# Layer 0 of a two-layer local-similarity kernel: VectorE adds the ratio in the first block of each tile, and GpSimd splits the rows of five blocks of eight

## The chip, the cores and the metric

The kernel runs on the 8 cores of one Trainium2 chip. Every core works alone on its own slab of the input, and nothing is exchanged between them. The metric is device time in microseconds of the slowest core. The profile is one execution, taken on the slowest core, core 2.

## What is computed

The input `x` is (2, 256, 256, 384) in float32. Two layers are applied, each of them `x = x + conv(gn(x))`. The group norm has 32 groups of 12 channels, without scale or shift. Cut to what matters:

```python
s   = box_sum(x, axis=2, w=5)                      # along W, zero padded
num = box_sum(s * s, axis=3, w=20)                 # along C
d   = box_sum(box_sum(x * x, axis=2, w=5), axis=3, w=20)
denum = d * c1[None, None, :, None]                # c1: how many pixels lie in the window
ratio = nan_to_num(num / denum, nan=1.0)

x = x + L0(_gn(x))
x = x + L1(_gn(x))
```

## The kernel before

**Tiling.** A core has one image of the two and 132 channels of the 384. Its pixels of one image row lie as two halves of 128 partitions. A tile is 16 image rows; 16 tiles make the image, and seven of them fit on chip at a time. A tile is worked off in four blocks of four rows, so a layer has 64 blocks. In layer 0 the blocks are numbered q = 0 to 63, in layer 1 q = 64 to 127, and block q is place q modulo 4 of its tile.

**One block.** TensorE does four sums for each block, by products with band matrices: `t_ps` (squares summed along W, L617), `den_ps` (that sum along C, the denominator, L673), `s_ps` (rows summed along W, L653) and `num_ps` (squares of it summed along C, the numerator, L692). Each of the four has one pair of PSUM banks, with no second one. `den_ps` takes its input in three bf16 parts, top, mid and low, that together carry the float32 value. `s_ps` is either one float32 product of the rows (16 passes for a block) or, where `in_thirds(q)` holds, three bf16 products of the rows' top, mid and low parts (24 passes). Before the change that is each odd block from 5 on in layer 0, and in layer 1 each block but the first five.

What the other engines do for a block:

- ScalarE takes the top part out of `t_ps` (L464), squares the centred rows of a later tile (L454), squares `s_ps` into `sT` (L472), and makes a guess of 1/den as exp(-ln(den)) (Ln at L513, Exp at L519).
- VectorE adds the slab's outer columns to `den_ps` (`whole_den`, L843), cuts the mid part of the next block (`cut_mid`, L858), refines the guess in two steps (`approach`, L805, which writes `den_ps`, and `refine`, L814, which writes `recip`), completes `num_ps` (`whole_num`, L848), and multiplies (`weigh`, L821: num times reciprocal, from PSUM into the SBUF buffer `recip`). The reciprocal comes out negative, so "adding the ratio" is a subtraction. Between these stand `bn_stats` (L729) on the finished tile before, for layer 1's group norm.
- GpSimd cuts the low part of the next block (`cut_low`, L386), the mid and low parts of rows ahead (`cut_rows_mid`, L364, three blocks ahead; `cut_rows_low`, L372, two ahead), and in layer 0 adds the ratio out of `recip` to the rows of the tile (`add_ratio`, L379). GpSimd does not read PSUM here.

In layer 1 the last step is another: VectorE multiplies in place in `num_ps` (`weigh_in_psum`, L829) and subtracts from there out of the rows (`add_from_psum`, L837); GpSimd adds nothing.

**The order.** All queues are written out by hand, one loop over q for each engine, with semaphores between them. VectorE's loop in layer 0 is, for block q:

```python
whole_den(q); cut_mid(q + 1); measure_share(visit, e, False)
approach(q);  refine(q);      whole_num(q)
weigh(q);     measure_share(visit, e, True)
```

`measure_share` issues `bn_stats` by the block's place e = q modulo 4 in its tile: none early and one late at place 0, two early and one late at places 1 to 3, and none in the first tile. From block 52 to 61 one `bn_aggr` more stands at the end of each block. GpSimd's loop is `cut_low(q + 1)`, `cut_rows_low(q + 2)` and `cut_rows_mid(q + 3)` if those blocks are in thirds, and `add_ratio(q)`. TensorE's is `squares_summed(q + 1)` (`t_ps`), `den_summed(q)`, `rows_summed(q + 1)` (`s_ps`), `num_summed(q)`.

Three waits tie the engines to each other. `den_summed(q)` waits for `refined` of block q - 1, as `refine` reads the same banks. `whole_den(q)` waits for `den_done` of block q, ScalarE's Ln for `whole_den`, and `approach` for the Exp. `num_summed(q)` waits in layer 0 for `weighed` of block q - 1, in layer 1 for `rows_out` of block q - 1.

Of the kernel before, what the change touches and what calls it, by code (L numbers as in the profile page):

```python
# [35 lines left out]
OUT = [120, 108]  # L36
# [3 lines left out]
BLOCKS = TILE_ROWS // BLOCK  # L40
# [4 lines left out]
CENTRED_VISITS = 1  # L45
RECIPS = 3
# [3 lines left out]
TINY = 2.0 ** -100  # L50
# [16 lines left out]
def similarity_layers_kernel(nc, x, bands_w, bands_c, shares, out):  # L67
# [28 lines left out]
    with ExitStack() as ctx:  # L96
# [155 lines left out]
        def in_thirds(q):  # L252

            if q < NBLOCK:
                return q % 2 == 1 and q > CENTRED_VISITS * BLOCKS
            return q >= NBLOCK + CENTRED_VISITS * BLOCKS

        def thirds_until(q):
            return sum(in_thirds(p) for p in range(q + 1))
# [26 lines left out]
        with nc.Block() as block:  # L286
# [50 lines left out]
            @block.gpsimd  # L337
            def _(pool):
                def centre(q):
                    layer, rows = place(q)  # L340
                    visit, e = divmod(q, BLOCKS)
                    if q % NBLOCK == 0:
                        pool.wait_ge(mean_ready, layer + 1)
                    if layer == 1:
                        pool.wait_ge(t_summed, 2 * NBLOCK)
                    n = IN[layer]
                    for part in pieces(q, FIRST):
                        segs = slice(part.start * PSEG, part.stop * PSEG)
                        count = segs.stop - segs.start
                        into = square[visit % 2][:, e * BSEG + segs.start:e * BSEG + segs.stop, 0:n]  # L350
                        nc.gpsimd.tensor_tensor(into, rows[:, segs, 0:n],
                                                mean_row[:, 0:n].unsqueeze(1).to_broadcast([P, count, n]),
                                                ALU.subtract).then_inc(rows_centred, 1)

                def cut_rows_mid(q):
                    visit, e = divmod(q, BLOCKS)
                    k = thirds_until(q) - 1
                    n = IN[q // NBLOCK]
                    rows = place(q)[1][:, :, 0:n]
                    if visit % TILES >= SLOTS:  # L360
                        pool.wait_ge(*fetched(visit))
                    if k >= 2:
                        pool.wait_ge(s_summed, split_blocks[k - 2] + 1)
                    nc.gpsimd.tensor_tensor(rows_mid[k % 2][:, :, 0:n], rows, top_half_rows(rows), ALU.subtract  # L364
                                            ).then_inc(rows_mid_cut, 1)

                def cut_rows_low(q):
                    k = thirds_until(q) - 1
                    pool.wait_ge(rows_mid_cut, k + 1)
                    n = IN[q // NBLOCK]  # L370
                    mid_rows = rows_mid[k % 2][:, :, 0:n]
                    nc.gpsimd.tensor_tensor(rows_low[k % 2][:, :, 0:n], mid_rows, top_half_rows(mid_rows), ALU.subtract  # L372
                                            ).then_inc(rows_low_cut, 1)

                def add_ratio(q):
                    rows = place(q)[1][:, :, 0:OUT[0]]
                    ratio = out_view(recip[q % RECIPS], 0).rearrange("p (s c) -> p s c", c=OUT[0])
                    pool.wait_ge(weighed, q + 1)
                    nc.gpsimd.tensor_tensor(rows, rows, ratio, ALU.subtract).then_inc(rows_out, 1)  # L379

                def cut_low(q):
                    n = IN[q // NBLOCK]
                    for part in pieces(q, ENDS):
                        bank = slice(part.start * BANK, part.stop * BANK)
                        pool.wait_ge(mid_cut, counted_half(q, ENDS, part.stop - 1))
                        nc.gpsimd.tensor_tensor(low[q % 2][0:n, bank], mid[q % 2][0:n, bank],  # L386
                                                top_half(mid[q % 2][0:n, :])[:, bank], ALU.subtract
                                                ).then_inc(low_cut, 1)

                for layer in range(LAYERS):  # L390
                    start, end = layer * NBLOCK, (layer + 1) * NBLOCK
                    centre(start)
                    centre(start + 1)
                    cut_low(start)
                    centre(start + 2)
                    for q in range(start, end):
                        if q + 1 < end:
                            cut_low(q + 1)
                        if q + 3 < start + CENTRED_VISITS * BLOCKS:
                            centre(q + 3)  # L400
                        if q + 2 < end and in_thirds(q + 2):
                            cut_rows_low(q + 2)
                        if q + 3 < end and in_thirds(q + 3):
                            cut_rows_mid(q + 3)
                        if layer == 0:
                            add_ratio(q)

            @block.scalar
# [145 lines left out]
            def _(pe):  # L554
# [123 lines left out]
                def num_summed(q):  # L678

                    layer = q // NBLOCK  # L680
                    n, m, at = IN[layer], OUT[layer], OUT[0] * layer
                    pe.wait_ge(s_taken, q + 1)
                    if q == 0:
                        pe.wait_ge(extra_taken, 3)
                    elif layer == 0:
                        pe.wait_ge(weighed, q)
                    else:
                        pe.wait_ge(rows_out, q)
                    for b in range(2):
                        for s in range(PSEG):  # L690
                            pixels = slice(b * BANK + s * P, b * BANK + (s + 1) * P)
                            last = nc.tensor.matmul(num_ps[:, b * BANK + s * m:b * BANK + (s + 1) * m],  # L692
                                                    sT[q % 2][0:n, pixels], band_c[0:n, at:at + m],
                                                    start=(s == 0), stop=(s == PSEG - 1), skip_group_check=True)
                    last.then_inc(num_done, 1)
# [17 lines left out]
            def _(dve):  # L713
# [109 lines left out]

                def weigh_in_psum(q, part):

                    sums = both_banks(num_ps, 1)[:, part, :]
                    dve.wait_ge(num_done, q + 1)
                    dve.wait_ge(refined, q + (part.stop if q in LAST else 1))
                    nc.vector.scalar_tensor_tensor(sums, sums, TINY, out_halves(recip[q % RECIPS], 1)[:, part, :],  # L829
                                                   ALU.add, ALU.mult).then_inc(weighed, 1)  # L830

                def add_from_psum(q, part):

                    rows = place(q)[1].rearrange("p (b s) c -> p b s c", b=2)[:, part, :, 0:OUT[1]]
                    ratio = both_banks(num_ps, 1).rearrange("p b (s c) -> p b s c", c=OUT[1])[:, part, :, :]
                    dve.wait_ge(weighed, q + (part.stop if q in LAST else 1))
                    nc.vector.tensor_tensor(rows, rows, ratio, ALU.subtract).then_inc(rows_out, 1)  # L837

# [58 lines left out]
                for layer in range(LAYERS):  # L897
# [9 lines left out]
                    for q in range(start, end):  # L907
                        visit, e = divmod(q, BLOCKS)
                        if layer == 0:
                            whole_den(q)  # L910
                        if q + 1 < end:
                            cut_mid(q + 1)
                        if layer == 0:
                            measure_share(visit, e, False)
                        approach(q)
                        refine(q)
                        if layer == 0:
                            whole_num(q)
                        if layer == 0:
                            weigh(q)  # L920
                        else:
                            for part in pieces(q, LAST):
                                weigh_in_psum(q, part)
                                add_from_psum(q, part)
                        if layer == 0:
                            measure_share(visit, e, True)
                            k = q - BLOCKS * (EARLY[1] + 1)
                            if 0 <= k < GROUPS - 1:
                                if k == 0:
                                    dve.wait_ge(tile_measured, TILES + EARLY[1])  # L930
                                join_early(1, range(k, k + 1))
# [62 lines left out]
```

## Time and profile before

| | |
|---|---|
| median of 3 runs | 966.06 us (965.64 to 966.37) |
| the profiled execution's own time | 966.43 us |
| its span, first to last instruction | 964.6 us |
| TensorE matmul, weight loads | 835.2 us, 819.2 us busy |
| VectorE | 841.9 us busy |
| ScalarE, GpSimd | 730.4 us, 722.3 us busy |
| layer 0's blocks | from 131.6 us (block 0) to 545.5 us (block 63) |

The shares of busy time are averages over four stages: the loading and measuring of the input (to about 115 us, in which TensorE does nothing), layer 0, the statistics between the layers (about 545 to 570 us), and layer 1. Only layer 0 is touched by the change. So the first view to take is the busy time by stretch, inside layer 0, and then the chain of work and the order of single instructions there. Where a span of an instruction overlaps with the next on the same engine, the distance from start to start is what one costs.

### The profile page before, as it was taken

The page shows a single profiled execution, that of the slowest core. Times are in us where ns is not written, and L with a number is a line of the kernel's source. Part 1 is how long each engine was busy: PE and PEld are TensorE (multiplying, and loading weights), DVE is VectorE, ACT ScalarE, POOL GpSimd, SP SyncE. Part 2 cuts the span into 40 slices and gives each one's busy share as a digit, 9 for nine tenths or more (in the row PEclk, how much of TensorE's full clock was granted, in tenths as well). Part 3 has the DMA queues.
Part 4 walks back from the last instruction along what each step waited for, and adds up shares of the span by engine and source line. Part 5 has one row for each costly group of instructions (what it writes and reads, how often), then busy time and mean ns, then how long its engine had stood idle before and what let it go on. Part 6 is the DMA issues. An engine that isn't in the chain of part 4 may idle for free.

```text
span 964.6 us, 24165 instructions; the slowest of 8 cores (961.3 to 964.6 us)
## 1 busy us (share of the span) xinstructions
PE 835.2 (87%) x9986; PEld 819.2 (85%) x9986; DVE 841.9 (87%) x1149; ACT 730.4 (76%) x1252; POOL 722.3 (75%) x389
## 2 busy tenths in 40 slices
PE   0000399999999999999999889999999999999997
PEld 0000289999999999999999769999999999999997
DVE  4878877999999999999999958888888888888888
ACT  0000089888889888988886369999999999999985
POOL 0000168999999999999988557888888888888884
PEclk9999999999999999999999999999999999999999
DMA  9999402244445555200000002554545454222224
GB/s 292 341 335 338 159 2 91 68 169 158 160 171 181 182 181 181 91 2 2 2 2 2 1 1 91 180 180 173 178 173 180 171 180 172 86 86 85 86 81 170
DMA packets 9901, 129.86 MB, mean 135 GB/s; under 512 B 1216, under 2 KB 1472, under 8 KB 2240
## 3 DMA queue, kind: packets, MB, share of 16 engines
q1 hardware_dynamic: 9792, 128.31, 38.4%
q8 instruction: 80, 1.31, 0.6%
q14 instruction: 29, 0.24, 0.1%
HBM read 74.24 MB, written 54.07 MB: 133 GB/s over the span
## 4 chain that ended last, share of the span: by engine, by line
PE 75%; DVE 10%; DMA 10%; ACT 3%; issue 1%; SPq 1%; ACTq 0%; DVEq 0%
PE t_ps L617 21%; PE num_ps L692 21%; PE s_ps L653 17%; PE den_ps L673 14%; DMA tile<-x_dram 6%; DMA band_c<-bands_c_dram 4%; DVE stats L729 3%; DVE den_ps L805 2%; DVE shared L814 2%; DVE shared L821 1%; DVE mid L858 1%; ACT shared L513 1%; PE num_ps L563 1%; ACT shared L519 1%; ACT square L454 1%
## 5 line engine op out<-in xcount | busy, mean ns | idle before, releaser
L386 POOL TENSOR_TENSOR low<-mid 128x1024 bf16<-128x1024 f32 (+3 forms) x131 | 242.8, 1854 | 63.7 <-DVE mid L858 63.7
L617 PE MATMUL t_ps<-band_w,square 128*128 128x130 f32 (+1 forms) x2048 | 252.3, 276 | 2.4 <-DVE mid L858 1.6
L692 PE MATMUL num_ps<-band_c,sT 128*128 128x120 f32 (+1 forms) x2048 | 253.2, 277 | 1.0 <-DVE tile L837 1.0
L617 PEld LDWEIGHTS t_ps<-band_w,square 128*128 128x128 f32 (+1 forms) x2048 | 238.8, 187 | 3.7 <-DVE mid L858 1.8
L692 PEld LDWEIGHTS num_ps<-band_c,sT 128*128 128x128 f32 (+1 forms) x2048 | 239.0, 192 | 1.2 <-issue 1.2
L464 ACT ACTIVATE top<-t_ps,rvar_col 128x512 bf16<-128x512 f32 (+1 forms) x256 | 172.8, 688 | 41.1 <-PE t_ps L617 27.5
L729 DVE BATCH_NORM_STATS2 stats<-tile 128x6 f32<-128x384 f32 (+3 forms) x357 | 166.7, 523 | 24.9 <-DMA tile<-x_dram 24.9
L805 DVE SCALAR_TENSOR_TENSOR den_ps<-den_ps,shared 128x960 f32<-128x960 f32 (+1 forms) x129 | 143.1, 1109 | 48.7 <-ACT shared L519 48.4
L379 POOL TENSOR_TENSOR tile<-tile,shared 128x960 f32<-128x960 f32 x64 | 142.8, 2231 | 43.8 <-DVE shared L821 43.8
L858 DVE SCALAR_TENSOR_TENSOR mid<-t_ps,rvar_col,top 128x1024 f32<-128x1024 f32 (+3 forms) x131 | 164.0, 1254 | 11.3 <-ACT top L464 6.7
L513 ACT ACTIVATE shared<-den_ps 128x480 f32<-128x480 f32 (+1 forms) x254 | 131.4, 551 | 55.3 <-DVE den_ps L843 54.6
L454 ACT ACTIVATE square<-tile,mean_row 128x384 f32<-128x384 f32 (+1 forms) x315 | 169.5, 604 | 0.0
L673 PE MATMUL den_ps<-band_b,top 128*128 128x120 bf16 (+1 forms) x1024 | 163.2, 214 | 5.3 <-DVE shared L814 4.8
L372 POOL TENSOR_TENSOR rows_low<-rows_mid 128x960 bf16<-128x960 f32 (+1 forms) x90 | 164.1, 1823 | 0.0
L364 POOL TENSOR_TENSOR rows_mid<-tile 128x960 f32<-128x960 f32 (+1 forms) x90 | 164.0, 1823 | 0.0
L673 PE MATMUL den_ps<-band_b,low 128*128 128x120 bf16 (+1 forms) x1024 | 162.9, 214 | 0.0
L673 PE MATMUL den_ps<-band_b,mid 128*128 128x120 bf16 (+1 forms) x1024 | 162.9, 214 | 0.0
L472 ACT ACTIVATE sT<-s_ps,less_col,rstd_col 128x1024 f32<-128x1024 f32 (+1 forms) x128 | 153.1, 1196 | 0.0
L814 DVE SCALAR_TENSOR_TENSOR shared<-den_ps,shared 128x960 f32<-128x960 f32 (+1 forms) x129 | 141.8, 1100 | 4.3
L519 ACT ACTIVATE shared<-shared 128x480 f32<-128x480 f32 (+1 forms) x254 | 133.8, 581 | 0.0
L653 PE MATMUL s_ps<-band_wb,tile 128*128 128x130 bf16 x720 | 127.4, 220 | 0.0
L653 PE MATMUL s_ps<-band_wb,rows_low 128*128 128x130 bf16 x720 | 127.2, 219 | 0.0
(71 smaller groups left out, 1116.7 us busy)
## 6 DMA issues: line engine op xcount, KB each, us to landing
tile<-x_dram SPq DMA_DIRECT2D x24, 2112.0 KB, 26.1
out_dram<-tile SPq DMA_DIRECT2D x15, 2112.0 KB, 7.8
first_layer_out<-tile SPq DMA_DIRECT2D x9, 2112.0 KB, 14.7
tile<-first_layer_out SPq DMA_DIRECT2D x9, 2112.0 KB, 9.8
tile<-x_dram SPq DMA_DIRECT2D x2, 1056.0 KB, 38.3
out_dram<-tile SPq DMA_DIRECT2D x3, 528.0 KB, 2.7
out_dram<-tile SPq DMA_DIRECT2D x2, 264.0 KB, 2.0
band_w<-bands_w_dram SPq DMA_DIRECT2D x1, 512.0 KB, 38.1
```

Source lines behind the costliest of these rows:

```text
L364: nc.gpsimd.tensor_tensor(rows_mid[k % 2][:, :, 0:n], rows, top_half_rows(rows), ALU.subtract).then_inc(rows_mid_cut, 1)
L372: nc.gpsimd.tensor_tensor(rows_low[k % 2][:, :, 0:n], mid_rows, top_half_rows(mid_rows), ALU.subtract).then_inc(rows_low_cut, 1)
L386: nc.gpsimd.tensor_tensor(low[q % 2][0:n, bank], mid[q % 2][0:n, bank], top_half(mid[q % 2][0:n, :])[:, bank], ALU.subtract).then_inc(low_ ...
L454: nc.scalar.activation(square[visit % 2][:, :, c], rows[:, :, c], ACT.Square, scale=-1.0, bias=mean_row[:, CG * k:CG * k + 1]).then_inc(ti ...
L464: nc.scalar.activation(top[q % 2][0:n, bank], t_ps[0:n, bank], ACT.Copy, scale=rvar_col[0:n, :]).then_inc(t_taken, 1)
L617: last = nc.tensor.matmul(t_ps[0:n, into:into + WN], square[visit % 2][:, e * BSEG + (2 * b + r) * HALVES + j, 0:n], band_w[:, 1, j, at:at ...
L653: last = nc.tensor.matmul(s_ps[0:height, into:into + WN], part, band, start=(r == 0 and j == 0 and i == 0), stop=(r == 1 and j == HALVES - ...
L673: last = nc.tensor.matmul(den_ps[:, b * BANK + s * m:b * BANK + (s + 1) * m], part, band_b[0:n, at:at + m], start=(s == 0 and i == 0), sto ...
L692: last = nc.tensor.matmul(num_ps[:, b * BANK + s * m:b * BANK + (s + 1) * m], sT[q % 2][0:n, pixels], band_c[0:n, at:at + m], start=(s == ...
L729: last = nc.vector.bn_stats(stats[:, k, column * 6:(column + 1) * 6], tile[:, :, CG * k:CG * (k + 1)])
L805: nc.vector.scalar_tensor_tensor(sums, sums, TINY, guess, ALU.add, ALU.mult).then_inc(near_done, 1)
L858: nc.vector.scalar_tensor_tensor(mid[q % 2][0:n, bank], t_ps[0:n, bank], rvar_col[0:n, :], top[q % 2][0:n, bank], ALU.mult, ALU.subtract). ...
```

## The change

In layer 0, in the first block of each tile (q modulo 4 is 0, 16 blocks), VectorE does what it does in layer 1: it multiplies in place in `num_ps` and subtracts from there out of the rows. GpSimd's `add_ratio` is left out in these blocks. The subtraction waits for `rows_out` to have reached q, that is, for GpSimd's `add_ratio` of block q - 1. TensorE's `num_summed(q)` waits for `rows_out` where VectorE adds in block q - 1. And beside the odd blocks, the blocks with q modulo 8 equal to 2 are summed in thirds (10, 18, 26, 34, 42, 50 and 58, seven blocks), for which GpSimd makes the mid and low rows.

```diff
         def in_thirds(q):

             if q < NBLOCK:
-                return q % 2 == 1 and q > CENTRED_VISITS * BLOCKS
+                return (q % 2 == 1 or q % 8 == 2) and q > CENTRED_VISITS * BLOCKS
             return q >= NBLOCK + CENTRED_VISITS * BLOCKS
+
+        def vector_adds(q):
+
+            return q >= NBLOCK or q % BLOCKS == 0
...
-                        if layer == 0:
+                        if not vector_adds(q):
                             add_ratio(q)
...
                     if q == 0:
                         pe.wait_ge(extra_taken, 3)
-                    elif layer == 0:
+                    elif vector_adds(q - 1):
+                        pe.wait_ge(rows_out, q)
+                    else:
                         pe.wait_ge(weighed, q)
-                    else:
-                        pe.wait_ge(rows_out, q)
...
                 def weigh_in_psum(q, part):

-                    sums = both_banks(num_ps, 1)[:, part, :]
+                    layer = q // NBLOCK
+                    sums = both_banks(num_ps, layer)[:, part, :]
+                    if layer == 0:
+                        dve.wait_ge(num_whole, q + 1)
                     dve.wait_ge(num_done, q + 1)
...
                 def add_from_psum(q, part):

-                    rows = place(q)[1].rearrange("p (b s) c -> p b s c", b=2)[:, part, :, 0:OUT[1]]
...
+                    layer = q // NBLOCK
+                    rows = place(q)[1].rearrange("p (b s) c -> p b s c", b=2)[:, part, :, 0:OUT[layer]]
...
+                    if q < NBLOCK and q > 0:
+                        dve.wait_ge(rows_out, q)
                     dve.wait_ge(weighed, q + (part.stop if q in LAST else 1))
...
-                        if layer == 0:
+                        if not vector_adds(q):
                             weigh(q)
                         else:
                             for part in pieces(q, LAST):
```

The queue of VectorE in block 4, the first of the second tile, up to the first instruction of block 5, before:

```order
L843 TENSOR_TENSOR den_ps<-den_ps,extra_addden 128x2x4x2 [waits den_done]
L858 SCALAR_TENSOR_TENSOR mid<-t_ps,rvar_col,top 128x1024 [waits t_taken,den_done]
L805 SCALAR_TENSOR_TENSOR den_ps<-den_ps,shared 128x2x480 [waits recip_done]
L814 SCALAR_TENSOR_TENSOR shared<-den_ps,shared 128x960 [waits near_done]
L848 TENSOR_TENSOR num_ps<-num_ps,extra_addnum 128x2x4x2 [waits num_done]
L821 SCALAR_TENSOR_TENSOR shared<-num_ps,shared 128x960 [waits refined,num_whole]
L729 BN_STATS stats<-tile 128x6 [waits rows_out]
L843 TENSOR_TENSOR den_ps<-den_ps,extra_addden 128x2x4x2 [waits den_done]
```

And now, where the program's lines are up to ten further down:

```order
L853 TENSOR_TENSOR den_ps<-den_ps,extra_addden 128x2x4x2 [waits den_done]
L868 SCALAR_TENSOR_TENSOR mid<-t_ps,rvar_col,top 128x1024 [waits t_taken,den_done]
L809 SCALAR_TENSOR_TENSOR den_ps<-den_ps,shared 128x2x480 [waits recip_done]
L818 SCALAR_TENSOR_TENSOR shared<-den_ps,shared 128x960 [waits near_done]
L858 TENSOR_TENSOR num_ps<-num_ps,extra_addnum 128x2x4x2 [waits num_done]
L836 SCALAR_TENSOR_TENSOR num_ps<-num_ps,shared 128x2x480 [waits refined,num_done,num_whole]
L847 TENSOR_TENSOR tile<-tile,num_ps 128x8x120 [waits weighed,rows_out]
L733 BN_STATS stats<-tile 128x6 [waits rows_out]
L853 TENSOR_TENSOR den_ps<-den_ps,extra_addden 128x2x4x2 [waits den_done]
```

One instruction of 960 elements is added, behind the multiplication and ahead of the late `bn_stats` and of the next block's first instruction. Nothing ahead of the multiplication has moved.

GpSimd's queue in the loop's rounds q = 6, 7 and 8 (the number behind `rows_mid`, `rows_low` and `tile` is that of the buffer), before:

```order
L386 TENSOR_TENSOR low1<-mid1 128x1024 [waits mid_cut]
L364 TENSOR_TENSOR rows_mid0<-tile6 128x1024 [waits s_summed]
L379 TENSOR_TENSOR tile0<-tile0,shared 128x8x120 [waits weighed]
L386 TENSOR_TENSOR low0<-mid0 128x1024 [waits mid_cut]
L372 TENSOR_TENSOR rows_low0<-rows_mid0 128x1024 [waits rows_mid_cut]
L379 TENSOR_TENSOR tile0<-tile0,shared 128x8x120 [waits weighed]
L386 TENSOR_TENSOR low1<-mid1 128x1024 [waits mid_cut]
L364 TENSOR_TENSOR rows_mid1<-tile6 128x1024 [waits s_summed]
L379 TENSOR_TENSOR tile6<-tile6,shared 128x8x120 [waits weighed]
```

And now:

```order
L390 TENSOR_TENSOR low1<-mid1 128x1024 [waits mid_cut]
L368 TENSOR_TENSOR rows_mid0<-tile6 128x1024 [waits s_summed]
L383 TENSOR_TENSOR tile0<-tile0,shared 128x8x120 [waits weighed]
L390 TENSOR_TENSOR low0<-mid0 128x1024 [waits mid_cut]
L376 TENSOR_TENSOR rows_low0<-rows_mid0 128x1024 [waits rows_mid_cut]
L368 TENSOR_TENSOR rows_mid1<-tile6 128x1024 [waits s_summed]
L383 TENSOR_TENSOR tile0<-tile0,shared 128x8x120 [waits weighed]
L390 TENSOR_TENSOR low1<-mid1 128x1024 [waits mid_cut]
L376 TENSOR_TENSOR rows_low1<-rows_mid1 128x1024 [waits rows_mid_cut]
L368 TENSOR_TENSOR rows_mid0<-tile6 128x1024 [waits s_summed]
```

Round 7 has one instruction more, the mid rows of block 10 ahead of the addition of block 7, and round 8 has the low rows of block 10 in place of its addition.

## Rows read from the trace of the kernel before

**Rows 1.** Busy time in two stretches of layer 0: length, PE, PEld, DVE, ACT, POOL, PEclk, DMA.

```profile
160.00:470.00 310.00, 310.00 (x3646) 309.38 (x3644) 289.24 (x407) 273.54 (x468) 284.61 (x145) 1.00 0.38 127
470.00:530.00 60.00, 59.35 (x696) 58.57 (x694) 56.47 (x86) 47.37 (x80) 53.57 (x28) 1.00 0.01 2
```

**Rows 2.** The chain that ended last, blocks 28 to 30: start us, us, what.

```profile
313.60 1.26 PE den_ps L673 x24
314.86 1.36 PE s_ps L653 x24
...
319.85 1.26 PE den_ps L673 x24
321.11 1.84 PE s_ps L653 x16
...
326.53 1.26 PE den_ps L673 x24
```

**Rows 3.** Timeline of VectorE, blocks 28, 29 and the start of 30: start us, us.

```profile
314.90 0.18 DVE L843 TENSOR_TENSOR den_ps<-den_ps,extra_addden 128x16 f32<-128x16 f32 x1 [0.29 <-PE den_ps L673]
...
317.16 1.17 DVE L805 SCALAR_TENSOR_TENSOR den_ps<-den_ps,shared 128x960 f32<-128x960 f32 x1 [0.89 <-ACT shared L519]
318.36 1.16 DVE L814 SCALAR_TENSOR_TENSOR shared<-den_ps,shared 128x960 f32<-128x960 f32 x1
...
319.64 1.16 DVE L821 SCALAR_TENSOR_TENSOR shared<-num_ps,shared 128x960 f32<-128x960 f32 x1
320.72 0.55 DVE L729 BATCH_NORM_STATS2 stats<-tile 128x6 f32<-128x384 f32 x1
321.18 0.17 DVE L843 TENSOR_TENSOR den_ps<-den_ps,extra_addden 128x16 f32<-128x16 f32 x1
...
324.63 1.16 DVE L814 SCALAR_TENSOR_TENSOR shared<-den_ps,shared 128x960 f32<-128x960 f32 x1
...
327.83 0.18 DVE L843 TENSOR_TENSOR den_ps<-den_ps,extra_addden 128x16 f32<-128x16 f32 x1 [0.29 <-PE den_ps L673]
```

**Rows 4.** Timeline of ScalarE, Ln and Exp of block 28.

```profile
315.12 1.03 ACT L513 ACTIVATE shared<-den_ps 128x480 f32<-128x480 f32 x2 [0.79 <-DVE den_ps L843]
316.03 1.09 ACT L519 ACTIVATE shared<-shared 128x480 f32<-128x480 f32 x2
```

**Rows 5.** Timeline of VectorE in layer 1, one block.

```profile
702.22 1.07 DVE L805 SCALAR_TENSOR_TENSOR den_ps<-den_ps,shared 128x864 f32<-128x864 f32 x1 [0.51 <-ACT shared L519]
...
704.48 1.07 DVE L829 SCALAR_TENSOR_TENSOR num_ps<-num_ps,shared 128x864 f32<-128x864 f32 x1
705.59 1.06 DVE L837 TENSOR_TENSOR tile<-tile,num_ps 128x864 f32<-128x864 f32 x1
706.56 1.28 DVE L858 SCALAR_TENSOR_TENSOR mid<-t_ps,rvar_col,top 120x1024 f32<-120x1024 f32 x1
```

**Rows 6.** Timeline of VectorE, first instruction of blocks 52 and 61.

```profile
470.05 0.18 DVE L843 TENSOR_TENSOR den_ps<-den_ps,extra_addden 128x16 f32<-128x16 f32 x1 [0.29 <-PE den_ps L673]
...
529.88 0.16 DVE L843 TENSOR_TENSOR den_ps<-den_ps,extra_addden 128x16 f32<-128x16 f32 x1
```

**Rows 7.** Timeline of VectorE, start of block 1.

```profile
138.25 0.18 DVE L843 TENSOR_TENSOR den_ps<-den_ps,extra_addden 128x16 f32<-128x16 f32 x1 [0.77 <-PE den_ps L673]
```

**Rows 8.** Timeline of ScalarE, Ln of block 1.

```profile
138.98 1.04 ACT L513 ACTIVATE shared<-den_ps 128x480 f32<-128x480 f32 x2
```

**Rows 9.** Timeline of GpSimd, blocks 27 and 28.

```profile
314.22 2.24 POOL L379 TENSOR_TENSOR tile<-tile,shared 128x960 f32<-128x960 f32 x1 [0.34 <-DVE shared L821]
316.42 1.89 POOL L386 TENSOR_TENSOR low<-mid 128x1024 bf16<-128x1024 f32 x1
318.27 1.89 POOL L364 TENSOR_TENSOR rows_mid<-tile 128x1024 f32<-128x1024 f32 x1
320.88 2.23 POOL L379 TENSOR_TENSOR tile<-tile,shared 128x960 f32<-128x960 f32 x1 [0.71 <-DVE shared L821]
```

More of the change, by code:

```diff
@@ L824, in weigh_in_psum @@
                 def weigh_in_psum(q, part):
-                    sums = both_banks(num_ps, 1)[:, part, :]
+                    layer = q // NBLOCK
+                    sums = both_banks(num_ps, layer)[:, part, :]
+                    if layer == 0:
+                        dve.wait_ge(num_whole, q + 1)
                     dve.wait_ge(num_done, q + 1)
                     dve.wait_ge(refined, q + (part.stop if q in LAST else 1))
-                    nc.vector.scalar_tensor_tensor(sums, sums, TINY, out_halves(recip[q % RECIPS], 1)[:, part, :],
+                    nc.vector.scalar_tensor_tensor(sums, sums, TINY, out_halves(recip[q % RECIPS], layer)[:, part, :],
                                                    ALU.add, ALU.mult).then_inc(weighed, 1)
                 def add_from_psum(q, part):
-                    rows = place(q)[1].rearrange("p (b s) c -> p b s c", b=2)[:, part, :, 0:OUT[1]]
-                    ratio = both_banks(num_ps, 1).rearrange("p b (s c) -> p b s c", c=OUT[1])[:, part, :, :]
+                    layer = q // NBLOCK
+                    rows = place(q)[1].rearrange("p (b s) c -> p b s c", b=2)[:, part, :, 0:OUT[layer]]
+                    ratio = both_banks(num_ps, layer).rearrange("p b (s c) -> p b s c", c=OUT[layer])[:, part, :, :]
+                    if q < NBLOCK and q > 0:
+                        dve.wait_ge(rows_out, q)
                     dve.wait_ge(weighed, q + (part.stop if q in LAST else 1))
```

## The prediction

> **What bounds the kernel now.** The change touches layer 0 alone, so I read the busy time by stretch inside layer 0 first. There the reader should see two stretches, not one [rows 1]. From 160 to 470 us TensorE's weight loads are busy 309.38 of 310 us, at the full granted clock, while VectorE is busy 93% and GpSimd 92%. From 470 us on TensorE is no longer full (58.57 of 60 us).
>
> Next comes the chain of work. Between blocks 28 and 30 it is TensorE alone, without a gap [rows 2]: the denominator sum of block 28 starts at 313.60, of block 29 at 319.85, of block 30 at 326.53. So a block whose successor is summed in thirds takes 6.25 us, and one whose successor is summed in float32 takes 6.68 us. A float32 block summed in thirds instead would save TensorE 0.43 us.
>
> But a full TensorE does not say how far behind the others are. For that I lay VectorE's timeline beside the chain [rows 3]. I call the first VectorE instruction of a block (L843, when its denominator is there) W. W of blocks 28, 29 and 30 is at 314.90, 321.18 and 327.83: 6.28 and 6.65 us, and this pair repeats over the tiles, so that a tile takes 2 x 12.93 = 25.86 us. Two things are to be seen between W of blocks 28 and 29. The idle time of the first block of a tile, 0.89 us, lies ahead of the approach at 317.16: it waits for ScalarE's Exp, which ends at 317.12 and began only after W, as the Ln did [rows 3, 4]. And from 317.16 on nothing is idle: refine at 318.36, multiplication at 319.64, late statistics at 320.72, and 0.46 us after that W of block 29, with no wait at all.
>
> There is a ring as well. From W to the end of refine it is 318.36 + 1.16 - 314.90 = 4.62 us; the next denominator sum starts 0.33 us after that (319.85), and W follows its start by 1.30 us (314.90 - 313.60): 6.25 us together, just what TensorE needs for a block before one in thirds [rows 2, 3]. The only spare is ahead of block 30: refine of block 29 ends at 324.63 + 1.16 = 325.79, and the sum starts at 326.53, 0.74 us later instead of 0.33. So the float32 block leaves the ring 0.41 us of room, and a block in thirds leaves none.
>
> **The change, part by part.**
>
> *The addition on VectorE.* The instruction itself is not in layer 0's trace, but layer 1 has its kin with 864 elements [rows 5]: multiplication in PSUM at 704.48, subtraction at 705.59, the next instruction at 706.56, that is 1.11 and 0.97 us. From 864 to 960 elements the approach grows from 1.07 to 1.17 us [rows 3, 5], so 0.10 us go on each: 1.21 + 1.07 = 2.28 us. The multiplication now takes 1.08 us to the next start (320.72 - 319.64). VectorE gets 1.20 us more in the first block of a tile. The bounds: at least 1.00 us (the 0.97 of the smaller tile), at most 1.33 us (the 0.13 us by which a dependent start follows later, added to 1.20). I take 1.20, as its row is the same instruction.
>
> No cover is there for it. It stands behind the idle 0.89 us, not in it, and between it and W of the next block VectorE is already full. So W to W of that block becomes 6.28 + 1.20 = 7.48 us. What is queued behind it: the late statistics and W of the next block, for which the Ln, the Exp, the approach and refine of that block wait, and for refine the sum after it.
>
> In the three other blocks of the tile nothing gives much back. Block at place 1: refine of it now ends 1.20 us later; where its successor is in float32 the room is 0.41 us and TensorE stops for 0.79; where it is in thirds TensorE arrives 0.43 us earlier and stops for 1.20. Either way W to W is VectorE's own work of that block. That is 6.65 less the idle 0.29, or 6.36 us, and 0.09 less where the next instruction is ready in time (0.46 us after the statistics' start, as in block 28, rather than its whole 0.55): 6.27. Place 2 keeps 6.28. Place 3, ahead of a float32 block, keeps TensorE's 6.65. The tile takes 7.48 + 6.27 + 6.28 + 6.65 = 26.68 us instead of 25.86: **0.82 us more**, in tiles of both kinds.
>
> *The seven blocks in thirds.* They save TensorE 7 x 0.43 = 3.0 us where TensorE decides. Each of them (10, 18 and so on) stands at place 2, right where TensorE would wait for the refine that the addition has delayed. I count nothing for them; the cover is the 1.20 us stop, and the saving shortens no tile.
>
> *Blocks 4 to 48.* The first blocks of 12 tiles lie in the stretch that TensorE fills: 12 x 0.82 = 9.8 us.
>
> *Blocks 52, 56 and 60.* From W of block 52 at 470.05 to W of block 61 at 529.88 are nine blocks of 6.65 us each, whatever their successor [rows 6]: there VectorE has one instruction more per block and decides already. Nothing is to spare, and the full price falls: 3 x 1.20 = 3.6 us.
>
> *Block 0.* Before, W of block 1 (138.25) waited 0.77 us for TensorE [rows 7], so the addition delays it by 0.43, to 138.68. ScalarE's Ln, which needs it, started only at 138.98, after a row of ScalarE work without a gap [rows 8]. Nothing.
>
> *GpSimd.* Its instructions cost 2.20 us for an addition and 1.85 for a cut, from start to start [rows 9]. In eight blocks it had eight additions and 16 cuts, 47.2 us; now it has six and 18, 46.5 us. What changes is where they stand. An addition starts 5.98 us after its block's W (320.88 - 314.90). After that of block 6 GpSimd is free 8.18 us after W of block 6, or 1.90 us after W of block 7. Three cuts and the addition of block 7 follow: it is free 9.65 us after W of block 7, or 3.0 us after W of block 8. The low part of block 9 is then ready at 4.9, where TensorE takes it at 4.95 at the earliest (319.85 - 314.90), and the low rows of block 10 at 6.7, where TensorE would take them at 6.2. But W of block 9 now comes at 7.48 and refine of block 9 at 12.1, and TensorE, even 0.5 us late here, is back ahead of it at 6.7 + 6.25 - 1.26 = 11.7 (a block before one in thirds, less its denominator sum) [rows 2]. It costs nothing as long as VectorE is the later one.
>
> *The new waits.* VectorE's addition in block 8 needs GpSimd's of block 7, done 3.0 us after W; it is due at 4.74 + 1.21 = 5.95. TensorE's numerator sum of the next block needs the addition, done at 7.1; it starts at the end of the row sums, at 4.95 + 1.26 + 1.36 = 7.6 at the earliest. Both are met.
>
> *Sum.* 9.8 + 3.6 = 13.4 us. The profiled execution took 966.43 us (span 964.6), 0.4 us over the median of 966.06. 966.43 + 13.4 = 979.8, against the median **979.5 us**. By the bounds of the addition, 1.00 and 1.33 us, the sum is 12 x 0.62 + 3.0 = 10.4 or 12 x 0.95 + 4.0 = 15.4: 976.5 to 981.5.
>
> **The rivals.**
>
> *TensorE decides, and gets shorter.* The weight loads are busy 99.8% [rows 1]. If the addition found cover after all (in the 0.29 us idle ahead of every other W, and by ScalarE running ahead), only TensorE's saving would show: 966.06 - 3.0 = **963.1 us**. It decides if VectorE's addition costs less than about 0.4 us to W of the next block. Against it speaks that W of block 29 follows the late statistics without a wait. The Trainium skill, page "Perfetto Trace Analysis", section "Identifying the Most-Contended Engine", says to judge TensorE by the busy share of its weight loads and to work on the most contended engine first; by that rule this change, which takes work from TensorE, is the right one and the time would be this rival's. The share agrees; the ring says that the share is not all. Chance 0.08.
>
> *GpSimd's four in a row.* If the addition is covered but the low part of block 9 and the low rows of block 10 come late by 0.2 and 0.5 us, these 0.7 us take back the 0.43 us of each of seven blocks: 966.06 + 7 x 0.27 = 968, or less: no change. Chance 0.06.
>
> *Float32 blocks catch up.* If the late W at place 1 were made good while TensorE does its longer block at place 3, only VectorE's own sum would count: 7.48 + 3 x 6.27 = 26.29, 0.43 a tile, 12 x 0.43 + 3.6 = 8.8: 974.9 us. Against it: a stopped TensorE has no work in hand, its 6.65 us follow the stop. Chance 0.12.
>
> *No room at all.* If each addition costs its 1.20 us in full (the 0.41 us of room is not there): 15 x 1.20 = 18: 984.1 us. Chance 0.08.
>
> **How the numbers follow.** The forecast has the remaining 0.66. The range reaches over the three slower cases with the bounds of the addition, 973 to 985; outside are the first two rivals and little more. A measurement of this kernel tells 0.2%, 1.9 us, from no change. Faster is the first rival, 0.08; same the second, 0.06; slower the rest, 0.86.
>
> **What would show it.** In the changed profile W to W of a tile's first block should be about 7.5 us, with the idle 0.9 us still ahead of the approach and the addition at 1.15 us behind the multiplication; TensorE should wait for refine once a tile, about 0.8 or 1.2 us ahead of the sum at place 2; tiles should take 26.7 us; GpSimd's mean share should fall. The forecast is wrong if W of place 1 is not late, or if TensorE's weight loads stay at 99.8%.

## The result, and the profile after

The changed kernel takes 979.92 us (median of 4 runs, 979.58 to 981.01), the kernel before 966.21 us (median of 4). The ratio is 1.0139, with a 95% interval of 1.0127 to 1.0151: slower by 13.7 us. Times of runs are medians of all their executions, while the ratios leave out a few executions that took 2 to 5% longer, with a lower granted clock on one die or both. The profile of after is of core 5, the slowest there, and that of before of core 2. So the two are compared by distances inside layer 0, not by absolute times.

Busy time by stretch, the changed kernel, the same columns as in [rows 1] (the stretches end 10 us later):

```profile
160.00:480.00 320.00, 312.16 (x3703) 307.44 (x3701) 302.14 (x420) 270.76 (x468) 280.65 (x145) 1.00 0.37 123
480.00:540.00 60.00, 57.06 (x674) 55.96 (x672) 56.12 (x83) 46.40 (x79) 51.13 (x27) 1.00 0.01 2
```

TensorE's weight loads fell from 99.8% to 96.1% of the long stretch, and VectorE rose from 93% to 94.4%. No engine reads as full there any more. Who decides is to be seen in the chain of work, here from block 24 (place 0 of its tile, whose block 26 is in thirds) to block 28:

```profile
293.63 0.19 DVE den_ps L853
293.85 1.03 ACT shared L517 x2
...
295.89 1.18 DVE den_ps L809
297.10 1.16 DVE shared L818
298.25 0.10 DVE num_ps L858
298.39 1.18 DVE num_ps L836
...
299.66 0.60 DVE tile L847
300.73 0.55 DVE stats L733
...
304.64 1.17 DVE shared L818
305.86 1.44 PE den_ps L677 x24
307.29 1.36 PE s_ps L657 x24
```

In [rows 2] this was TensorE alone. Now it leaves TensorE at W of the first block, waits for ScalarE's Ln and Exp, and runs through VectorE, with the new addition (L847) in it, until refine of block 25 lets TensorE on at 305.86.

VectorE in blocks 28 and 29, which answers to [rows 3]:

```profile
320.28 0.18 DVE L853 TENSOR_TENSOR den_ps<-den_ps,extra_addden 128x16 f32<-128x16 f32 x1 [0.19 <-PE den_ps L677]
...
322.55 1.17 DVE L809 SCALAR_TENSOR_TENSOR den_ps<-den_ps,shared 128x960 f32<-128x960 f32 x1 [0.89 <-ACT shared L523]
323.75 1.16 DVE L818 SCALAR_TENSOR_TENSOR shared<-den_ps,shared 128x960 f32<-128x960 f32 x1
...
325.04 1.17 DVE L836 SCALAR_TENSOR_TENSOR num_ps<-num_ps,shared 128x960 f32<-128x960 f32 x1
326.31 1.15 DVE L847 TENSOR_TENSOR tile<-tile,num_ps 128x960 f32<-128x960 f32 x1
327.38 0.56 DVE L733 BATCH_NORM_STATS2 stats<-tile 128x6 f32<-128x384 f32 x1
327.85 0.17 DVE L853 TENSOR_TENSOR den_ps<-den_ps,extra_addden 128x16 f32<-128x16 f32 x1
```

The idle 0.89 us still lies ahead of the approach. The multiplication and the addition take 1.27 + 1.07 us where the multiplication alone took 1.08, and W of block 29 follows 7.57 us after W of block 28, instead of 6.28.

What TensorE then waits for is in its weight loads. In the tile of block 24 (block 26 in thirds), and in that of block 28 (block 30 in float32):

```profile
298.73 0.10 PEld L677 LDWEIGHTS den_ps<-band_b,top 128*128 128x128 bf16 x1 [0.34 <-issue]
300.54 0.10 PEld L657 LDWEIGHTS s_ps<-band_wb,tile 128*128 128x128 bf16 x1 [0.53 <-issue]
...
305.86 0.10 PEld L677 LDWEIGHTS den_ps<-band_b,top 128*128 128x128 bf16 x1 [0.33 <-DVE shared L818]
...
332.50 0.10 PEld L677 LDWEIGHTS den_ps<-band_b,top 128*128 128x128 bf16 x1 [0.79 <-DVE shared L818]
```

In the float32 tile TensorE stops once, for refine, 0.79 us. In the other it stops three times, 0.34 + 0.53 + 0.33 = 1.20 us in all. The first two are put down to "issue" in the weight loads. For the first, the matmuls' own row names GpSimd:

```profile
298.76 0.21 PE L677 MATMUL den_ps<-band_b,top 128*128 128x120 bf16 x1 [0.18 <-POOL low L390]
```

And both stops end just behind GpSimd's instructions:

```profile
296.72 1.90 POOL L390 TENSOR_TENSOR low<-mid 128x1024 bf16<-128x1024 f32 x1
298.57 1.90 POOL L376 TENSOR_TENSOR rows_low<-rows_mid 128x1024 bf16<-128x1024 f32 x1
300.42 1.90 POOL L368 TENSOR_TENSOR rows_mid<-tile 128x1024 f32<-128x1024 f32 x1
```

The low part of block 25 (L390), which the denominator sum reads, is ready at 298.62, and the low rows of block 26 (L376), which the row sum reads, at 300.47, 0.11 and 0.07 us before TensorE goes on.

The starts of VectorE's first instruction give one table for all kernels of this study: W to W, for places 0 to 3, in the tile whose place 2 is in thirds (blocks 24 to 27) and in the next, repeated to within a few hundredths from block 8 to 39 except where the text says so:

| kernel | tile of block 24 | next tile | both |
|---|---|---|---|
| before | 6.28, 6.65, 6.28, 6.65 | 6.28, 6.65, 6.28, 6.65 | 51.72 |
| changed | 7.57, 6.27, 6.27, 6.54 | 7.57, 6.27, 6.27, 6.54 | 53.30 |
| addition only | 7.57, 6.27, 6.27, 6.54 | 7.57, 6.26, 6.27, 6.54 | 53.29 |
| thirds only | 6.49, 7.75, 6.80, 6.68 | 6.28, 6.65, 6.28, 6.65 | 53.58 |
| changed, no addition | 6.50, 6.80, 6.28, 6.65 | 6.30, 6.63, 6.28, 6.64 | 52.08 |
| changed, half the addition | 7.06, 6.32, 6.29, 6.64 | 7.07, 6.27, 6.27, 6.54 | 52.46 |

From W of block 4 to W of block 52 before took 310.30 us and after 319.83, 9.53 more. From W of block 52 to W of block 63 it is 75.45 and 79.12, 3.67 more. From W of block 0 to W of block 4 it is 28.18 and 28.19.

### The profile page after: what moved, and what is told of

It is laid out like the page before. It is cut to its first block, busy times and chain, and to the rows that moved or that the text cites. A ratio compares the mean times of both kernels' runs of the same rounds, so it can differ in the third digit from the quotient of the medians.

```text
span 978.0 us, 24317 instructions; the slowest of 8 cores (974.6 to 978.0 us)
## 1 busy us (share of the span) xinstructions
PE 837.2 (86%) x10042; PEld 816.3 (83%) x10042; DVE 859.4 (88%) x1165; ACT 727.5 (74%) x1252; POOL 712.9 (73%) x387
## 4 chain that ended last, share of the span: by engine, by line
PE 57%; DVE 25%; DMA 9%; ACT 5%; issue 3%; SPq 1%; DVEq 0%; ACTq 0%
PE t_ps L621 16%; PE num_ps L696 16%; PE s_ps L657 12%; PE den_ps L677 12%; DMA tile<-x_dram 6%; DVE stats L733 5%; DVE den_ps L809 5%; DVE shared L818 5%; DMA band_c<-bands_c_dram 4%; DVE mid L868 3%; ACT shared L517 2%; DVE num_ps L836 2%; DVE shared L825 2%; ACT shared L523 1%; DVE tile L847 1%
## 5 line engine op out<-in xcount | busy, mean ns | idle before, releaser
L390 POOL TENSOR_TENSOR low<-mid 128x1024 bf16<-128x1024 f32 (+3 forms) x131 | 242.8, 1854 | 96.7 <-DVE mid L868 95.7
L468 ACT ACTIVATE top<-t_ps,rvar_col 128x512 bf16<-128x512 f32 (+1 forms) x256 | 169.8, 689 | 36.4 <-PE t_ps L621 25.1
L368 POOL TENSOR_TENSOR rows_mid<-tile 128x960 f32<-128x960 f32 (+1 forms) x97 | 177.4, 1829 | 0.0
L376 POOL TENSOR_TENSOR rows_low<-rows_mid 128x960 bf16<-128x960 f32 (+1 forms) x97 | 177.3, 1828 | 0.0
L657 PE MATMUL s_ps<-band_wb,tile 128*128 128x130 bf16 x776 | 137.3, 220 | 2.7 <-issue 2.7
L657 PE MATMUL s_ps<-band_wb,rows_low 128*128 128x130 bf16 x776 | 137.0, 219 | 0.0
L657 PE MATMUL s_ps<-band_wb,rows_mid 128*128 128x130 bf16 x776 | 137.0, 219 | 0.0
```

The source lines that it names most:

```text
L468: nc.scalar.activation(top[q % 2][0:n, bank], t_ps[0:n, bank], ACT.Copy, scale=rvar_col[0:n, :]).then_inc(t_taken, 1)
L657: last = nc.tensor.matmul(s_ps[0:height, into:into + WN], part, band, start=(r == 0 and j == 0 and i == 0), stop=(r == 1 and j == HALVES - ...
```

## The experiments

The theories. *Ring*: the addition delays W of the next block, and everything from the Ln to TensorE's next denominator sum behind it, by its time on VectorE's queue. *GpSimd*: the cuts that moved are late for TensorE, and that is the loss.

**The addition alone.** `in_thirds` as before.

```diff
-                return (q % 2 == 1 or q % 8 == 2) and q > CENTRED_VISITS * BLOCKS
+                return q % 2 == 1 and q > CENTRED_VISITS * BLOCKS
```

> The addition on VectorE alone; the seven blocks stay in float32. Ring theory (the addition makes the next block's start on VectorE late, TensorE then waits for refine): the first block of a tile still takes 7.57 us on VectorE and a tile 26.65 us, whether block 2 of eight is in thirds or not, so 979 to 981 us, as the whole change. GpSimd theory (the lost time comes from the cuts that were moved, which are late for TensorE): no cut has moved here, so 966 us. If the thirds did give TensorE their 3.0 us under the loss: 983 us.

978.59 us, ratio 1.0131 (1.0116 to 1.0146), 0.4 us below the expected 979 to 981. The table shows layer 0 unchanged to 0.01 us in two tiles, and W of block 0 to W of block 63 is 427.28 us here and 427.14 in the whole change. So the addition makes the whole loss, and the seven blocks in thirds neither add to it nor give anything back. The 1.3 us between the medians lie outside layer 0's blocks: in the two profiles 0.3 us ahead of W of block 0 and 1.2 us behind W of block 63. They are not explained.

**The thirds alone.** The kernel before with the new `in_thirds`.

> The seven blocks in thirds alone; GpSimd keeps all additions. Ring theory: the first block of a tile is back at 6.28 us on VectorE; what is left is GpSimd, which has eight additions and 18 cuts, 50.9 us, in eight blocks of 51.3 us, and stands late after the rounds 7 and 8: the low part of block 10 of each eight comes about 1.4 us late, so 0 to 1.5 us more for each of seven blocks, 966 to 976 us, with TensorE waiting for GpSimd and not for refine. If TensorE alone counted: 963 us.

976.87 us, ratio 1.0110 (1.0093 to 1.0127), just above what was expected. The stops of TensorE around block 26:

```profile
297.91 0.10 PEld L673 LDWEIGHTS den_ps<-band_b,top 128*128 128x128 bf16 x1 [0.24 <-issue]
299.72 0.10 PEld L653 LDWEIGHTS s_ps<-band_wb,tile 128*128 128x128 bf16 x1 [0.52 <-issue]
...
305.66 0.10 PEld L673 LDWEIGHTS den_ps<-band_b,top 128*128 128x128 bf16 x1 [0.95 <-issue]
307.47 0.10 PEld L653 LDWEIGHTS s_ps<-band_wb,tile 128*128 128x128 bf16 x1 [0.53 <-issue]
```

0.24 + 0.52 + 0.95 + 0.53 = 2.24 us, less the 0.43 that the block in thirds saves: 1.81, where the table says 53.58 - 51.72 = 1.86. Each of the four ends 0.07 to 0.12 us behind one of GpSimd's cuts, and GpSimd was busy 305.34 of 320 us in the long stretch. Two cuts more find no place on it while it adds in every block.

**The change without its addition.** `add_from_psum` returns at once in layer 0's blocks 4, 8 and so on, so the ratio is missing from these rows, and the late statistics signal `rows_out`.

```diff
                     layer = q // NBLOCK
+                    if layer == 0 and q > 0:
+                        return
...
                             last.then_inc(tile_measured, 1)
+                        if groups.start == 0:
+                            last.then_inc(rows_out, 1)
```

> The whole change, but the addition itself is left out in the first block of each tile except the first (so these rows keep the layer's input); the late statistics carry its signal, and no instruction stands in its place. Ring theory: the first block of a tile falls back to about 6.3 us, the 13 us are gone, and GpSimd's late cuts (0.7 us in eight blocks, seen behind the loss) now show against the 0.43 us of each block in thirds: 964 to 968 us. GpSimd theory: 980 us, as GpSimd's queue is that of the change.

966.95 us, ratio 1.0007 (0.9997 to 1.0016): no loss clear of the noise is left, with GpSimd's queue that of the change. Two tiles take 52.08 us, 0.36 more than before. That is GpSimd's lateness (52.08 less TensorE's own 51.72 - 0.43, 0.79 us) against the saving of 0.43. TensorE's only two stops there are

```profile
295.64 0.10 PEld L677 LDWEIGHTS den_ps<-band_b,top 128*128 128x128 bf16 x1 [0.25 <-issue]
297.45 0.10 PEld L657 LDWEIGHTS s_ps<-band_wb,tile 128*128 128x128 bf16 x1 [0.52 <-issue]
```

So even an addition that cost VectorE nothing would have made this change no gain.

**Half the addition.** VectorE adds 480 of the 960 elements; the other half is left out.

```diff
+                    if layer == 0:
+                        rows, ratio = rows[:, :, 0:2, :], ratio[:, :, 0:2, :]
                     nc.vector.tensor_tensor(rows, rows, ratio, ALU.subtract).then_inc(rows_out, 1)
```

> The whole change, but VectorE adds only half of the block's rows (480 of 960 elements); the other half is left out. Ring theory: the instruction is 0.50 us shorter, the first block takes 7.07 us, still beyond the room of 0.41 us, so each of 15 tiles gives back the whole 0.50 us: 979.9 - 7.5 = 972.4 us. If the loss were a fixed price of the wait or of the moved cuts: 980 us. If the room were larger than 0.7 us: 966 to 968 us.

972.07 us, ratio 1.0056 (1.0036 to 1.0076). From the addition's start to the next instruction it is now 0.57 us instead of 1.07, and W to W of the first block falls by the same 0.50 us (7.57 to 7.07). The loss follows the instruction's length.

**The same time on VectorE in two places.** To tell place from amount, two `bn_stats` on a constant, which nobody reads, were put into the change without its addition, once ahead of the approach and once behind the multiplication.

```diff
+                def two_more(q):
+                    for i in range(2):
+                        nc.vector.bn_stats(spare[:, 6 * i:6 * i + 6], band_w[:, 1, :, 0:192])
...
+                        if layer == 0 and e == 0 and q > 0:
+                            two_more(q)
                         approach(q)
...
+                        if layer == 0 and e == 0 and q > 0:
+                            two_more(q)
                         if layer == 0:
                             measure_share(visit, e, True)
```

Each of the two kernels has one of the two calls.

> The change without its addition (as in the run before, these rows keep the layer's input), and in each first block two statistics instructions more, 0.98 us, whose result nobody reads, ahead of the approach, in VectorE's idle 0.89 us. Ring theory: the work lies in the gap and delays the approach by 0.1 us, where nothing is to spare: 967 + 15 x 0.1 = 968 us. If VectorE's amount of work in the block counted, not its place: 967 + 13 = 980 us, as the next run.

> The same two instructions, 0.98 us, behind the multiplication, where the addition stood. Ring theory: W of the next block is 0.98 us later, less the room of 0.41 us in tiles where a float32 block follows (and that is lost again at the last place), so 967 + 15 x 0.8 = 979 us, 976 to 981. If the addition's price were in its operands or its wait and not in its time on the queue: 967 us.

In the gap: 967.36 us, ratio 1.0008 (0.9998 to 1.0018), against 966.95 and 1.0007 without them, so no price that is clear of the noise. The rows show them in the idle time, and the approach 2.26 us after W, as ever:

```profile
315.97 0.18 DVE L856 TENSOR_TENSOR den_ps<-den_ps,extra_addden 128x16 f32<-128x16 f32 x1 [0.29 <-PE den_ps L678]
...
317.26 1.01 DVE L896 BATCH_NORM_STATS2 spare<-band_w 128x6 f32<-128x384 f32 x2
318.23 1.17 DVE L810 SCALAR_TENSOR_TENSOR den_ps<-den_ps,shared 128x960 f32<-128x960 f32 x1
```

Behind the multiplication: 972.80 us, ratio 1.0073 (1.0058 to 1.0088), W to W of the first block 7.22 us. The same two instructions stand 1.29 us after W in the one kernel and 5.83 us after it in the other, and the times differ by 5.4 us: the place on the queue makes the price. The expected 979 was too much, mostly for its 0.8 us a tile. It took the room to be lost again at the last place, and it is not: counted from the kernel before, a tile costs 7.22 + 6.27 + 6.27 + 6.55 - 25.86 = 0.45 us, the first block's 0.94 less what places 1 and 3 give back. And it was added to a kernel that already loses 0.36 us in two tiles to GpSimd, which VectorE's lateness hides.

**The addition in the last block of a tile**, with the thirds and without them.

```diff
-            return q >= NBLOCK or q % BLOCKS == 0
+            return q >= NBLOCK or q % BLOCKS == 3
```

> The whole change, but VectorE adds in the last block of each tile in place of the first. Ring theory: the first block is back at 6.28 us; the last takes 6.27 + 1.27 = 7.54 us, where TensorE needs 6.65; a float32 block behind place 1 still takes its 6.65 in every second tile: tiles of 26.75 and 26.37 us in turn, 0.70 us more than before on average, 12 x 0.70 + 3 x 1.27 = 12.2, 978.4 us. If the loss were bound to the idle 0.89 us of the first block, the addition would find more cover at the last place, where TensorE's block is longer: 970 us.

> The addition on VectorE in the last block of each tile, the seven blocks in float32. It is to tell what of the run with the last block (982.7 us) was GpSimd's: there every second tile took 27.04 us, with 6.40 and 6.80 us at places 1 and 2, against 26.64 in the others. If that was GpSimd's late cuts, all tiles take 26.64 us now: 982.7 - 6 x 0.40 = 980.3 us. If it was VectorE's: 982.7 us.

982.74 us (ratio 1.0176, 1.0160 to 1.0192) and 979.94 us (1.0141, 1.0124 to 1.0158). With the thirds, the tile of block 24 took 27.04 us (6.27, 6.41, 6.79, 7.57) and the other 26.64; without, both took 26.65. With the thirds TensorE stops ahead of block 26 for 0.29 and 0.52 us, 0.11 and 0.06 us behind the ends of GpSimd's cuts. So 2.8 of the 4.3 us above the expected 978.4 were GpSimd's late cuts, which VectorE no longer hides there; I had not counted them. The other 1.5 us stay without the thirds: the tiles take 26.65 us there, where those of the expectation take 26.56 on average. The last place is no better than the first for the addition.

**The same, with the statistics spread anew** (two early in the first block, none late in the first and last).

```diff
-                    first = 0 if e == 0 else 3 * e - 2 + 2 * late
-                    return range(first, first + (1 if late else 2 * (e > 0)))
+                    first = [0, 2, 5, 8][e] + 2 * late
+                    return range(first, first + ((1 if e in (1, 2) else 0) if late else 2))
```

> As the run with the addition in the last block, and the statistics spread anew: two early ones in the first block, in its idle 0.89 us, and none late in the first and last. Ring theory: the last block takes 7.08 us, the first 6.25, tiles of 26.26 and 25.88 us: 12 x 0.21 + 3 x 0.4 = 3.7 us over the kernel before, 970 us. Best case, if VectorE's smaller sum is all that counts: 25.8 us a tile, 966 us.

974.79 us, ratio 1.0092 (1.0078 to 1.0106). Expected were 970 us, by tiles of 25.88 (with a block in thirds) and 26.26; in blocks 16 to 23 they took 26.57 (6.14, 6.53, 6.80, 7.10) and 26.18 us. The first is 0.7 us over, at the places where GpSimd's cuts were late with the thirds in the runs before. In the tile of block 24 TensorE stops there for the same 0.29 and 0.52 us, again 0.11 and 0.07 us behind a cut's end; no run without the thirds was made of this order.

**One statistics instruction from the first block to the last**, in the changed kernel.

```diff
-                    first = 0 if e == 0 else 3 * e - 2 + 2 * late
-                    return range(first, first + (1 if late else 2 * (e > 0)))
+                    if e == 0:
+                        return range(0)
+                    first = 3 * (e - 1) + 2 * late
+                    return range(first, first + (1 + (e == 3) if late else 2))
```

> The whole change, with the first block's late statistics instruction moved to the end of the last block. VectorE's sum over a tile is the same. Ring theory: the first block takes 7.57 - 0.46 = 7.11 us, the last 6.73 in place of 6.54, so a tile gives back 0.27 us in 12 tiles and nothing in the last three: 979.9 - 3.2 = 976.7 us. If VectorE's sum decided: 980 us.

974.87 us, ratio 1.0092 (1.0078 to 1.0106). VectorE's work over a tile is the same, and the tile takes 7.08 + 6.28 + 6.27 + 6.73 = 26.36 us instead of 26.65: 3.5 us from W of block 4 to W of block 52, where 3.2 were expected. Behind that 0.5 us more come from block 60 (7.46 us instead of 7.92), whose statistics instruction now stands behind W of block 63; a last 1 us lies outside layer 0's blocks and is not explained.

**The kernel before with that instruction in the gap.** The first block's late statistics stand ahead of the approach.

```diff
-                    return range(first, first + (1 if late else 2 * (e > 0)))
+                    return range(first, first + (int(e > 0) if late else 2 if e > 0 else 1))
```

> The kernel before, with the first block's one late statistics instruction moved early, into the idle 0.89 us ahead of the approach. Ring theory: VectorE has 0.46 us to spare in each first block, TensorE fills the first 12 tiles all the same, and only blocks 52, 56 and 60, which VectorE decides, gain 0.4 us each: 965 us. If VectorE's time in the first block counted in every tile: 966.2 - 15 x 0.46 = 959 us.

964.19 us (962.70 to 965.11, 11 runs), ratio 0.9979 (0.9970 to 0.9988): faster than both kernels, by 0.2% against the kernel before. VectorE now idles at the end of the first block,

```profile
315.05 0.18 DVE L843 TENSOR_TENSOR den_ps<-den_ps,extra_addden 128x16 f32<-128x16 f32 x1 [0.29 <-PE den_ps L673]
...
316.65 0.56 DVE L729 BATCH_NORM_STATS2 stats<-tile 128x6 f32<-128x384 f32 x1 [0.22 <-POOL tile L379]
317.31 1.17 DVE L805 SCALAR_TENSOR_TENSOR den_ps<-den_ps,shared 128x960 f32<-128x960 f32 x1
...
321.30 0.18 DVE L843 TENSOR_TENSOR den_ps<-den_ps,extra_addden 128x16 f32<-128x16 f32 x1 [0.35 <-PE den_ps L673]
```

and TensorE takes its 25.86 us a tile as before: 310.30 us from W of block 4 to W of block 52 in both. The gain is behind that, 73.31 instead of 75.45 us from W of block 52 to W of block 63. Of these 2.14 us, 1.33 are blocks 52, 56 and 60, where VectorE decides (6.66, 6.65 and 6.65 us before, 6.26, 6.19 and 6.18 now; 1.2 were expected). The rest is block 62, which took 7.29 to 7.30 us on every core before and takes 6.28 to 7.30 from core to core here; what sets it is not shown.

## Why the prediction was right, and where it missed

*What bounds the kernel.* Right. The ring of W, Ln, Exp, approach, refine and the next sum has no room before a block in thirds, and 0.41 us before one in float32: the stop of 0.79 us was forecast for the float32 tile and is 0.79 in the trace.

*The addition's price.* 1.20 us forecast, 1.29 measured in W to W (6.28 to 7.57). The instruction's 1.15 us and the start after it (1.07) are as worked out from layer 1. The rest is 0.06 us more between multiplication and addition (1.27, not 1.21), 0.02 ahead of the multiplication and 0.01 behind the addition. The 0.06 come with the new wait, which the prediction put at nothing as met (the last section has the rows).

*The tile.* 7.48, 6.27, 6.28 and 6.65 forecast, 7.57, 6.27, 6.27 and 6.54 measured, 26.68 against 26.65. Two small misses cancel, and that the sum came so close is partly luck. Place 3 is shorter, since W of that block is now set by VectorE without a wait for TensorE. So of the 1.29 us place 1 gives back 0.38 and place 3 0.11, and 0.79 stay.

*Sum.* 9.8 us forecast for the first 12 tiles, 9.5 measured; 3.6 for blocks 52, 56 and 60, 3.7 measured; nothing for block 0, 0.01 measured.

*The thirds at nothing.* Right, and shown by the run with the addition alone. But the stop of 1.20 us for refine, ahead of the block in thirds at place 2, was not what it was taken for: TensorE does lose 1.20 us there, only 0.33 of it for refine, and the rest earlier, for GpSimd's two late cuts. Those were worked out as 4.9 and 6.7 us after W; in the trace they end 4.99 and 6.84 after it. The first was forecast to be just in time, and TensorE waited 0.34 us.

*The rivals.* That TensorE decides, by which the time would have been 963.1 us, fell: the weight loads were at 99.8% before, and cutting TensorE's work gave nothing. The Trainium skill, page "Perfetto Trace Analysis", section "Identifying the Most-Contended Engine", says to work on the most contended engine first, told for TensorE by its weight loads; the share of 99.8% agrees with that, the time by it did not come, and the measurement decides. That GpSimd's four in a row take back the saving is true of the change without its addition, 966.95 us: its 0.2 and 0.5 us are 0.25 and 0.52 there. That float32 blocks catch up holds for 0.11 of the 0.38 us at place 3, in tiles of both kinds. That there is no room at all fell: 0.79 us a tile stay of 1.29, and only in blocks 52, 56 and 60 nearly all of it does (27.88 and 27.86 us instead of 26.60 and 26.58 in the tiles of 52 and 56).

On ports: the addition runs beside GpSimd's cuts (those at 298.57 and 300.42 above), takes 1.15 us, and the cuts keep their 1.90.

```profile
299.66 1.15 DVE L847 TENSOR_TENSOR tile<-tile,num_ps 128x960 f32<-128x960 f32 x1
```

The Trainium skill, page "SBUF — State Buffer", section "Who interferes with whom", says that a VectorE instruction with at most one input in SBUF, outside its two-port modes, does not contend with GpSimd; here one input is the tile and the other lies in PSUM, and the rows agree.

## What to carry to other kernels

An idle time on an engine is worth what stands behind it in the queue. Here 0.89 us of idle was free for work placed in it (two instructions in each of 15 blocks, with no loss clear of the noise) and of no use to the addition, which stands 3.8 us behind its end. So before an engine gets more work, follow its queue from the gap to the next instruction that somebody waits for, and where another engine reads 99.8% busy, measure how late this one may be: a ring that fits it to a few hundredths of a microsecond turns most of an addition into a stop.

## What was not expected of the hardware

One wait more, though long met, seems to take 0.07 us of VectorE's queue. In blocks 4 to 60 the addition starts 1.27 to 1.28 us after the multiplication, and it waits for the multiplication and for GpSimd's `rows_out`. In block 0 it waits for the multiplication alone, and there the same pair stands as in layer 1's rows scaled to 960 elements (1.21):

```profile
136.95 1.17 DVE L836 SCALAR_TENSOR_TENSOR num_ps<-num_ps,shared 128x960 f32<-128x960 f32 x1
138.15 1.15 DVE L847 TENSOR_TENSOR tile<-tile,num_ps 128x960 f32<-128x960 f32 x1
```

That is 1.20 us. In the chain of block 24 an instruction of the queue, L846 (the wait for the multiplication), lies between the two:

```profile
299.56 0.03 issue
299.59 0.02 DVEq L846
299.61 0.04 issue
```

In the program the pair differs between block 0 and these blocks by that wait alone, so it is the likely cause; no run takes it out by itself.
